# First attention: the values of a quad of heads as one block of sixteen TensorE instructions

### Which function is being tuned?

```python
B, C, T = 16, 128, 256; H, K = 16, 8
q = jnp.einsum('oc,bct->bot', Wq, layernorm(x)) + bq[None, :, None]
k = jnp.einsum('oc,bct->bot', Wk, ctx) + bk[None, :, None]
v = jnp.einsum('oc,bct->bot', Wv, ctx) + bv[None, :, None]
scores = jnp.einsum('bhkt,bhks->bhts', q, k) * SCALE
p = jax.nn.softmax(scores, axis=-1)
out = jnp.einsum('bhts,bhks->bhkt', p, v)
x = x + jnp.tanh(g) * (jnp.einsum('oc,bct->bot', Wo, out.reshape(B, H*K, T)) + bo[None, :, None])
```

### Which lines change?

In the first attention both halves of a quad follow the same head. The half that stood behind heads 2, 6, 10 and 14 now stands behind heads 3, 7, 11 and 15, right ahead of the half that was there. The instructions, their data and their number are the same. The second attention keeps its places.

```diff
-                if k in (2, 3) and within(b4):
-                    values(b4, 3, k - 2)
+                if k == 3 and within(b4):
+                    values(b4, 3, 0, 1)
...
-                if k in (6, 7, 10, 11, 14, 15) and within(b3):
-                    values(b3, k // 4 - 1, k % 2)
+                if k in (7, 11, 15) and within(b3):
+                    values(b3, k // 4 - 1, 0, 1)
```

### What does the profiler show before the change?

The page is one execution under the profiler, slowest core; times in us unless marked ns, Lnnn a source line. Parts: engine busy times, 40 slices in busy tenths (PEclk is TensorE's granted clock), DMA queues, the critical chain, the costliest instruction groups (busy, mean ns, idle before and its releaser), DMA issues.

```text
span 735.7 us, 13724 instructions
## 1 busy us (share of the span) xinstructions
PE 652.3 (89%) x4738; PEld 343.7 (47%) x4738; DVE 520.7 (71%) x1245; ACT 371.1 (50%) x616; POOL 343.9 (47%) x402
## 2 busy tenths in 40 slices
PE   3889999999999989989853789899988899999996
PEld 1233333333333345778530344444443367777763
DVE  3888989888889479936346889899864864333336
ACT  2047778788777644345421556566642203444420
POOL 3745646657431110177376887642010036777630
PEclk9999999999999999999985889999999999999998
DMA  6945545565632293054563677785218312222237
GB/s 151 208 109 138 144 119 140 155 172 148 173 91 82 58 308 80 1 158 142 187 181 99 184 208 220 193 213 166 71 39 268 84 40 68 88 88 81 71 116 255
DMA packets 110151, 101.12 MB, mean 137 GB/s; under 512 B 26344, under 2 KB 95629, under 8 KB 109611
## 3 DMA queue, kind: packets, MB, share of 16 engines
q1 hardware_dynamic: 100259, 80.52, 39.0%
q0 software_dynamic: 8352, 18.74, 9.2%
q10 hardware_dynamic: 1472, 0.99, 0.6%
HBM read 58.49 MB, written 24.40 MB: 113 GB/s over the span
## 4 chain that ended last, share of the span: by engine, by line
PE 58%; DVE 17%; issue 7%; POOL 7%; DMA 5%; SPq 3%; ACT 2%; POOLq 0%; ACTq 0%; DVEq 0%
PE O L478 10%; PE S L433 10%; PE ST L1567 6%; DVE mx L597 5%; POOL spare L305 4%; PE ST L441 3%; PE ST L1481 3%; PE M L1584 2%; PE S L1584 2%; PE M L527 2%; PE M L520 2%; SPq L170 2%; DMA QS<-mxT 1%; DMA PX<-xn,TI 1%; PE M L1512 1%
## 5 line engine op out<-in xcount | busy, mean ns | idle before, releaser
L597 DVE TENSOR_REDUCE mx<-S 128x2 f32<-128x512 f32 x384 | 251.2, 684 | 37.9 <-PE S L433 36.4
L353 ACT ACTIVATE PX<-ST 128x1024 f32<-128x1024 f32 x192 | 196.2, 1024 | 95.9 <-PE ST L441 91.6
L433 PE MATMUL S<-QS 62*128 62x256 bf16 (+1 forms) x768 | 151.8, 293 | 37.7 <-DVE mx L597 29.9
L441 PE MATMUL ST<-QS 64*128 64x256 bf16 (+1 forms) x768 | 141.1, 278 | 2.6 <-DMA QS<-mxT 2.6
L478 PE MATMUL O<-PX,VA 128*32 128x256 f32 x1536 | 123.9, 395 | 0.1
L433 PEld LDWEIGHTS S<-QS 62*128 62x128 bf16 (+1 forms) x768 | 48.1, 97 | 156.8 <-DVE mx L597 104.7
L305 POOL DMA_INDIRECT spare<-ye,GI x64 | 67.9, 1060 | 25.0 <-issue 12.7
L1685 POOL DMA_INDIRECT PX<-xn,TI x39 | 39.8, 1020 | 54.4 <-DVE K1n L1874 38.9
L441 PEld LDWEIGHTS ST<-QS 64*128 64x128 bf16 (+1 forms) x768 | 54.0, 97 | 17.5 <-issue 9.0
L810 POOL DMA_INDIRECT PX<-xn,TI x32 | 34.1, 1064 | 53.5 <-DVE spare L1196 44.1
L1567 PE MATMUL ST<-EGU,Cb 128*128 x156 | 52.7, 460 | 0.3 <-ACT Cb L1640 0.3
(11 more groups left out here) (299 smaller groups left out, 1111.4 us busy)
## 6 DMA issues: line engine op xcount, KB each, us to landing
QS<-QKs SPq DMA_DIRECT2D x93, 128.0 KB
QS<-keys SPq DMA_DIRECT2D x16, 512.0 KB, 4.7
keys<-spare SPq DMA_DIRECT2D x96, 64.0 KB, 2.1
QS<-QKs SPq DMA_DIRECT2D x93, 64.0 KB
EGU<-in_ew SPq DMA_DIRECT2D x16, 256.0 KB, 4.5
xn<-spare SPq DMA_DIRECT2D x8, 512.0 KB, 10.3
ye<-QKc SPq DMA_DIRECT2D x32, 128.0 KB, 2.1
VA<-in_val SPq DMA_DIRECT2D x16, 256.0 KB, 2.9
```

What stands on the lines that cost most here:

```text
L353: e.activation(M["PX"][pair % 4][:, :], M["ST"][pair % 2][:, :], ACT.Exp, scale=A.scale).then_inc(A.exp, 1)
L433: got = e.matmul(M["S"][n % 2][:, 256 * a:256 * a + 256], QS[:, 0, 128 * a:128 * a + 128], QS[:, 1, :], start=True, stop=True)
L441: got = e.matmul(M["ST"][(NP * t + k // 2) % 2][:, 512 * u + 256 * a:512 * u + 256 * a + 256], QS[:, 1, 128 * a:128 * a + 128], QS[:, 0, : ...
L597: e.tensor_reduce(M["mx"][b % 2][:, :, A.row_of_max(head)], M["S"][n % 2][:, :].rearrange("p (a s) -> p a s", a=2), AX.X, ALU.max, negate= ...
```

### How fast was the old version?

| | before |
|---|---|
| median of three | 737.7 us (737.46 to 739.45) |
| profiled execution: its span | 735.7 us |
| TensorE matmul busy | 652.3 us (89%) |
| VectorE busy | 520.7 us (71%) |
| ScalarE busy | 371.1 us (50%) |
| L597 VectorE maxima | 384 of 684 ns, 251.2 us |
| L478 values and exponentials | 1536 instructions, 123.9 us |

### Did it help?

The kernel now needs 0.88% more time.

The kernel with the joined blocks took 745.3 us (median of four, 742.8 to 747.0) against 738.4 us before (median of four): a ratio of 1.0088, interval 1.0056 to 1.0121, so some 6.5 us slower (the two medians are 6.9 us apart). The forecast was 743.5 us with a range of 734 to 750. The profiled execution is the longest of the four after the change and the shortest of the four before it, so the difference of their spans, 745.2 us against 735.7 us, is the larger figure of the two.

The account below looks back on a forecast made before the run. The prediction took TensorE and VectorE to bound the first attention in turn. Twelve steps losing 0.4 us and four losing 1.0 us summed to 9 us, taken as 6 us: 743.5 us, range 734 to 750.

Parts of the forecast that it names:

- The saving: TensorE's values blocks, first attention: joined block 1.05 us in place of 1.24, 0.19 us less per quad, 0.76 us per step.
- The wait: Odd heads, first attention: TensorE arrives early, needing the maximum two heads back; head 15 waits about 0.6 us for head 13's.
- The twelve steps with projections: First attention: VectorE catches up at the step's start; output starts some 0.4 us later per step, 12 x 0.4 us.
- Heads 2 to 12: Within one step of the first attention: these heads give back nearly all of the saving of 0.76 us per step.
- The steps without projections: Four steps of the first attention: head 3 waits as well, each step grows by near 1.0 us, 4 x 1.0 us.
- The total: Whole kernel: 12 x 0.4 + 4 x 1.0 = 9 us slower, taken as 6 us since VectorE's other work may hide part.
- The way to the other side: Idle ahead of odd heads under 0.1 us, most of 12 us saved, about 729 us; chance of over 0.3% faster 0.20.

### Why was the prediction right, and where it missed?

The kernel became 0.88% slower (interval 0.56% to 1.21%), and the main cause is this: the half of the values behind each even head had been work that TensorE did while VectorE took a maximum. With that place empty TensorE comes to the odd head 0.30 to 0.66 us too early and waits for the maximum two heads back, as the scores have two buffers. Moving the half does not bring the odd head forward by as much as it takes: the scores of head 15 start 1.17 us behind those of head 13 before and after. The four waits make 1.9 us a step; the joined blocks save 0.76 us. Shown by computing the first half of the values once more in each of the four emptied places, 0.62 us of useless work each: it cost 0.62 us a step instead of 2.5 us, and none at all behind heads 2 and 14. Also shown by leaving the first half out altogether: 2.5 us less work a step brought 0.56 us, and the odd heads still waited.

Point by point:

- *The saving.* The prediction took 0.19 us per quad from a block of 1.05 us instead of 1.24 us, and 0.76 us a step. Measured: 1.61 us instead of 1.79 us for two heads and their values where nothing waits, 0.18 us. Right. (The 0.90 us from head to head that it started from cannot be read from the rows shown with it, but the trace has it.)
- *The wait.* The prediction said that the odd head arrives early, with 0.28 us between scores, and that head 15 waits 0.6 us. Measured 0.66 us at head 15, by starts of scores. Right, and it fits what happens when the maximum is made short: with maxima over half of the keys (0.43 us in place of 0.69 us) the joined step is 12.7 us and the one with the halves apart 13.1 us, so the same change is then a gain of some 0.4 us a step.
- *The twelve steps with projections, "where VectorE catches up at the step's start", 0.4 us each.* This step failed: a step with projections grew by 1.04 to 1.05 us where nothing else disturbed it, and by 0.92 us in the mean of eight. The missed term is VectorE's own work between the maxima of heads 0 and 1: the statistics of a later sequence's normalization and the reciprocals of the denominators, 1.0 us together. VectorE does catch up at the step's start, where it is idle for 0.91 us, but this work puts the maximum of head 1 off, and head 3 waits 0.60 us for it. The one step that has projections and no statistics has no wait at head 3 and grew by 0.38 us, the size that was forecast.
- *Heads 2 to 12 "give back nearly all of the saving".* They gave back more: by quads +0.42, +0.14 and +0.12 us.
- *The steps without projections, near 1.0 us.* Measured 0.97 and 0.96 us in the first two of the four. The last two lose nothing: from head 4 of the first of them no maxima are left, so nothing waits for them, and from there to the end of the attention the changed kernel gained 2.0 us, more than the 1.5 us that eight blocks save; the rest was not followed. That was left out of the sum.
- *The total.* The rows summed to 9 us and the prediction took 6 us of it because other work "may hide part". The profiled execution grew by 9.5 us and the median by 6.9 us. The 6 us came near by luck: errors of both signs met, and the discount had no row under it. Up to the output of step 10 the kernel was 10.1 us behind, where 0.4 us a step made 4.4 us; the last two steps gave back 2.0 us, where the sum had a loss of 2.0 us. The loss reached 12.4 us by steps and was 10.4 us at the first attention's end and 9.1 us at the second attention's outputs; what gave back those 1.3 us was not followed. The four executions of each kernel differ by 2 us before and 4 us after, and the two profiled ones are the shortest before and the longest after.
- *The way to the other side* (switching costs more, VectorE keeps up, 729 us) did not come: VectorE nearly kept up only with the maxima made short, and even there head 15 waited 0.30 us.

The price is each quad's own wait, and it adds up. With only the quads of heads 7 and 11 joined a step grew by 0.18 us; with only those of heads 3 and 15 by 0.85 us; all four gave 1.04 us. What sets each wait is what lies between the odd head's scores and those two heads back. Ahead of heads 7 and 11 these are the transposed maxima and the context's values, which keep TensorE occupied. Ahead of head 3 these are the projections, but VectorE's statistics put the maximum off. Ahead of head 15 there is nothing: the denominators stand ahead of head 13, where they cover no maximum that head 15 needs. VectorE's normalization is not the cause there, since it runs behind the maximum of head 13.

A third buffer for the scores might be the direct cure; no run shows it: the two of S, two of ST at twice the width, O and M1 hold 4,096 float32 columns. The Trainium skill, "PSUM — Partial Sum Buffer", section "Specifications (TRN2)", gives 8 banks of 512 float32 values per partition, so none is free.

### What carries over to other kernels?

Where two engines hand buffers to each other in a ring of two, filler work between the hand-overs is worth its place as well as its length: merging two fillers into one saves the switching once and opens an idle place of one producer-consumer turn. Before joining, compare, at every place, the time that is left between an instruction and the one that needs its buffer back (0.51 us from head 13 to head 15 here, which is 1.17 us less the wait of 0.66 us) with the time until the buffer comes free (1.17 us: the scores, the maximum and the hand-overs), and add what else the other engine does there. Such a price is read per place in the timeline, by starts of the same instruction, and not from busy shares, which fell here while the time rose.

### What did the runs show of the hardware?

Sixteen float32 matmul instructions on four strips of 32 columns took 1.00 us to the next scores and eight took 0.57 us, so eight more cost 0.43 us and getting in and out 0.14 us, beside some 0.05 us ahead of the block. The profile's busy time of TensorE is a poor guide to this: the same 1,536 instructions of L478 count 123.9 us before and 110.9 us after, since overlapping spans are merged.
